# The latents' attention scores in three fp32r products of high and low parts

**Trace summary.** The page is one execution under the profiler, slowest core; times in us unless marked ns, Lnnn a source line. Parts: engine busy times, 40 slices in busy tenths (PEclk is TensorE's granted clock), DMA queues, the critical chain, the costliest instruction groups (busy, mean ns, idle before and its releaser), DMA issues.

```text
span 207.5 us, 3090 instructions; the slowest of 8 cores (206.4 to 207.5 us)
## 1 busy us (share of the span) xinstructions
PE 178.2 (86%) x955; PEld 129.8 (63%) x955; DVE 132.1 (64%) x347; ACT 130.0 (63%) x291; POOL 127.7 (62%) x144
## 2 busy tenths in 40 slices
PE   1379798889999796999979889799869999999983
PEld 1256676568887465654665465557747788888861
DVE  3459538676566958377873667575588556666562
ACT  3069638999766568698995878841366454454451
POOL 0569974699589746069864499952024955656640
PEclk9995899999999997899999999999999999999999
DMA  5999999500000000000000000000000000000001
GB/s 117 278 272 327 321 322 331 229 0 0 5 0 0 0 3 2 0 2 0 0 3 0 0 0 3 0 2 3 0 0 0 2 3 0 0 0 0 3 0 52
DMA packets 4994, 11.82 MB, mean 57 GB/s; under 512 B 497, under 2 KB 2290, under 8 KB 4850
## 3 DMA queue, kind: packets, MB, share of 16 engines
q1 hardware_dynamic: 4258, 10.07, 15.2%
q0 software_dynamic: 144, 1.18, 1.7%
q10 hardware_dynamic: 576, 0.38, 1.1%
HBM read 11.36 MB, written 0.26 MB: 56 GB/s over the span
## 4 chain that ended last, share of the span: by engine, by line
PE 46%; ACT 16%; DVE 14%; POOL 12%; issue 6%; DMA 2%; POOLq 1%; ACTq 0%; DVEq 0%
PE bank L761 16%; PE bank L773 10%; ACT sc L1234 6%; POOL w_lo L507 4%; DVE sc L1655 4%; POOL h_lo L530 4%; PE bank L954 3%; PE bank L632 3%; DMA first<-in_first 2%; PE bank L745 2%; PE bank L870 2%; ACT sq L1196 2%; PE bank L837 2%; DVE small L1659 2%; PE bank L893 2%
## 5 line engine op out<-in xcount | busy, mean ns | idle before, releaser
L530 POOL TENSOR_TENSOR h_lo<-h,h_hi 128x512 fp32r<-128x512 f32 x38 | 48.7, 1294 | 32.1 <-ACT h_hi L1131 32.0
L507 POOL TENSOR_TENSOR w_lo<-w_raw,w_hi 128x384 fp32r<-128x384 f32 (+1 forms) x40 | 40.5, 1035 | 10.1 <-DVE g L1509 2.9
L1121 ACT ACTIVATE act_t<-bank 128x512 f32<-128x512 f32 (+2 forms) x42 | 23.9, 578 | 25.3 <-PE bank L761 25.3
L1523 DVE TENSOR_TENSOR h<-act_t,bank 128x512 f32<-128x512 f32 x36 | 24.6, 686 | 22.6 <-ACT act_t L1121 22.4
L538 POOL TENSOR_TENSOR sc<-sc,small 128x320 f32<-128x320 f32 x32 | 22.5, 724 | 16.0 <-DVE small L1666 15.6
L1131 ACT CAST h_hi<-h 128x512 fp32r<-128x512 f32 (+2 forms) x42 | 24.7, 595 | 4.3 <-DVE h L1520 2.0
L761 PE MATMUL bank<-xs_hi,w_hi 128*128 128x512 f32 (+1 forms) x68 | 26.9, 396 | 0.0
L761 PE MATMUL bank<-xs_lo,w_hi 128*128 128x512 f32 (+1 forms) x68 | 26.7, 393 | 0.0
L761 PE MATMUL bank<-xs_hi,w_lo 128*128 128x512 f32 (+1 forms) x68 | 26.7, 393 | 0.0
L1534 DVE TENSOR_TENSOR h<-h,bank 128x512 f32<-128x512 f32 x36 | 24.2, 685 | 2.9
L1234 ACT ACTIVATE sc<-sc,small,rqb 128x320 f32<-128x320 f32 x32 | 20.7, 648 | 6.2 <-DVE small L1659 6.1
(11 more groups left out here) (220 smaller groups left out, 345.4 us busy)
## 6 DMA issues: line engine op xcount, KB each, us to landing
w_raw<-in_w SPq DMA_DIRECT2D x7, 576.0 KB, 19.1
w_raw<-in_w SPq DMA_DIRECT2D x8, 384.0 KB, 8.0
sel<-in_sel POOLq DMA_DIRECT2D x1, 1152.0 KB, 12.3
wa_raw<-in_wa SPq DMA_DIRECT2D x2, 384.0 KB, 10.4
w_raw<-in_w SPq DMA_DIRECT2D x1, 573.0 KB, 23.6
x_res<-in_x SPq DMA_DIRECT2D x2, 128.0 KB, 5.3
wA<-in_wA SPq DMA_DIRECT2D x1, 256.0 KB, 3.0
wo<-in_wo SPq DMA_DIRECT2D x1, 256.0 KB, 10.1
```

Source lines behind the costliest of these rows:

```text
L507: return pool.tensor_tensor(lo[:, at:at + width], raw[:, at:at + width], hi[:, at:at + width].bitcast(F32), ALU.subtract)
L530: pool.tensor_tensor(h_lo[0:w, u % HS_BUFS, :], h32[0:w, u % H_BUFS, :], h_hi[0:w, u % HS_BUFS, :].bitcast(F32), ALU.subtract).then_inc(S. ...
L1121: act.activation(act_t[0:w, u % 2, part], a_bank(u)[0:w, part], ACT.Silu).then_inc(S.silu, 1)
L1523: ins_ = dve.tensor_tensor(h, a, b, ALU.mult)
```

**Old kernel.**

| what | value |
|---|---|
| time, median of 3 runs | 209.06 us (209.0 to 209.37) |
| the profiled execution's own time | 209.44 us |
| its span, slowest core | 207.5 us (all cores: 206.4 to 207.5) |
| TensorE matmuls, busy | 178.2 us, 86% |
| VectorE, busy | 132.1 us, 64% |
| ScalarE, busy | 130.0 us, 63% |
| GpSimd, busy | 127.7 us, 62% |
| chain that ended last | PE 46%, ACT 16%, DVE 14%, POOL 12% |

**Reference program.**

```python
x = layer_norm(x, ln_x_w, ln_x_b)                  # context, 64 rows a batch
latents = layer_norm(latents, ln_l_w, ln_l_b)      # 256 rows a batch
q = latents @ Wq
k, v = jnp.split(jnp.concatenate([x, latents], axis=1) @ Wkv, 2, axis=-1)
q, k, v = (to_heads(q), to_heads(k), to_heads(v))  # 8 heads of 64
q = l2norm(q) * q_scale
k = l2norm(k) * k_scale
sim = jnp.einsum('bhid,bhjd->bhij', q, k) * 8.0    # <- these scores
attn = jax.nn.softmax(jnp.where(full_mask, sim, max_neg), axis=-1)
out = layer_norm(jnp.einsum('bhij,bhjd->bhid', attn, v) @ Wo, ln_o_w, ln_o_b)
```

**Patch.** The turned queries and keys are kept as two fp32r tensors each, a high part that ScalarE rounds from PSUM and a low part that VectorE makes as the difference of PSUM and high part. Each score tile becomes three accumulating fp32r products per head, high by high, low by high, high by low. The first needs the high parts alone (`c_th`); the PSUM bank of a turned tile is now free when VectorE has read it, as `c_tq` and `c_tk` are counted there. The first slot's score banks change places, and `q32` and `k32` hold two tiles in place of four.

```diff
@@ -287,12 +287,13 @@
         kc32, vc32 = (sb(n, [P, INNER], scope=scope_c) for n in ("kc32", "vc32"))
         lat32 = sb("lat32", [P, TOK], scope=scope_c)
         kv_hi, kv_lo = (sb(n, [P, TOK], F32R, scope=scope_c) for n in ("kv_hi", "kv_lo"))
-        q32, k32, v32 = (sb(n, [P, TILES, INNER], scope=scope_c) for n in ("q32", "k32", "v32"))
+        q32, k32 = (sb(n, [P, 2, INNER], scope=scope_c) for n in ("q32", "k32"))
+        v32 = sb("v32", [P, TILES, INNER], scope=scope_c)
+        qc_hi, qc_lo = (sb(n, [P, 4, NT], F32R, scope=scope_c) for n in ("qc_hi", "qc_lo"))
         sq = sb("sq", [P, 2, INNER], scope=scope_c)
         ss = sb("ss", [P, 2 * TILES + 1, H1], scope=scope_c)
         rqb = sb("rqb", [P, 3, (2 * TILES + 1) * H1], scope=scope_c)
-        qcT = sb("qcT", [P, NB, 4, NT], scope=scope_c)
-        kcT = sb("kcT", [P, NB, 4, KEYS], scope=scope_c)
+        kc_hi, kc_lo = (sb(n, [P, NB, 4, KEYS], F32R, scope=scope_c) for n in ("kc_hi", "kc_lo"))
         sc = sb("sc", [P, 3, 4, KEYS], scope=scope_c)
         smalls = [sb(f"small{i}", [P, 4, 4], scope=scope_c) for i in range(3)]
         pcT = sb("pcT", [P, 2, 3, 512], scope=scope_c)
...
@@ -454,7 +455,7 @@
         PT_BANKS = (2, 3, 7)
         N_BANKS, L_BANKS = (7, 3), (1, 3)
 
-        SCORE_BANKS = {(m, t): {(0, 1): (2, 7), (1, 0): (4, 3), (4, 1): (5, 6), (5, 1): (5, 6)}.get((m, t), (0, 1)) for m in range(SLOTS) for t in range(2)}
+        SCORE_BANKS = {(m, t): {(0, 0): (2, 7), (1, 0): (4, 3), (4, 1): (5, 6), (5, 1): (5, 6)}.get((m, t), (0, 1)) for m in range(SLOTS) for t in range(2)}
 
         LAST_PT_BANKS = (0, 1, 7)
 
@@ -891,7 +892,7 @@
                     for k in (0, 1):
                         for t in range(2):
                             mm = pe.transpose(to[:, k * NT + t * P:k * NT + (t + 1) * P],
-                                              from_[:, 2 * b + t, (c + k) * P:(c + k + 1) * P], eye[:, :])
+                                              from_[:, t, (c + k) * P:(c + k + 1) * P], eye[:, :])
                 mm.then_inc(c_turned, 1)
 
             def c_out(b, groups):
@@ -905,21 +906,27 @@
             def c_scores(m, t):
 
                 b, g = divmod(m, 4)
-                pe.wait_ge(c_tq, TQ.index(("tq", b, g // 2 * 2)) + 1)
-                pe.wait_ge(c_tk, TK.index(("tk", b, g // 2 * 2)) + 1)
+                queries, keys = TQ.index(("tq", b, g // 2 * 2)) + 1, TK.index(("tk", b, g // 2 * 2)) + 1
+                pe.wait_ge(c_th, TURNS.index(("tk", b, g // 2 * 2)) + 1)
                 if m < AHEAD:
                     if (m, t) == (1, 0):
                         pe.wait_ge(c_lat, 1)
                     if (m, t) == (1, 1):
-                        pe.wait_ge(c_sm, 2)
+                        pe.wait_ge(c_sm, 4)
                 elif (m, t) == (4, 1):
                     pe.wait_ge(c_tk, len(TK))
                 else:
                     pe.wait_ge(c_sm, {(5, 0): 18, (5, 1): 20, (6, 0): 22}.get((m, t), 4 * m + 2 * t))
-                for half in range(2):
-                    part = slice(64 * half, 64 * half + 64)
-                    pe.matmul(bank[SCORE_BANKS[m, t][half]][:, 0:KEYS], qcT[part, b, g, t * P:(t + 1) * P], kcT[part, b, g, :],
-                              start=True, stop=True).then_inc(c_s, 1)
+                for n, (q, k) in enumerate(((qc_hi, kc_hi), (qc_lo, kc_hi), (qc_hi, kc_lo))):
+                    if n == 1:
+                        pe.wait_ge(c_tq, queries)
+                        pe.wait_ge(c_tk, keys)
+                    for half in range(2):
+                        part = slice(64 * half, 64 * half + 64)
+                        mm = pe.matmul(bank[SCORE_BANKS[m, t][half]][:, 0:KEYS], q[part, g, t * P:(t + 1) * P],
+                                       k[part, b, g, :], start=(n == 0), stop=(n == 2))
+                        if n == 2:
+                            mm.then_inc(c_s, 1)
 
             def c_turn_p(m, kt):
 
@@ -1172,15 +1179,15 @@
 
             def inverse_root(to, log, v, add, at, count, mul=1.0):
 
-                act.activation(log, v, ACT.Ln, scale=mul, bias=add).then_inc(c_logs, 1)
-                act.wait_ge(c_logs, at)
+                act.activation(log, v, ACT.Ln, scale=mul, bias=add).then_inc(c_roots, 1)
+                act.wait_ge(c_roots, at)
                 act.activation(to, log, ACT.Exp, scale=-0.5).then_inc(count, 1)
 
             def c_norms(b):
 
                 n0, n1 = (H1, 5 * H1) if b == 0 else (5 * H1, 9 * H1)
                 act.wait_ge(c_floor, b + 2)
-                inverse_root(rqb[:, 1, n0:n1], rqb[:, 2, n0:n1], rqb[:, 0, n0:n1], 0.0, 3 + b, c_rq)
+                inverse_root(rqb[:, 1, n0:n1], rqb[:, 2, n0:n1], rqb[:, 0, n0:n1], 0.0, 5 + b, c_rq)
 
             def c_inputs(b):
                 part = slice(b * NT, (b + 1) * NT)
@@ -1204,7 +1211,7 @@
                     if kind == "v":
                         act.copy(v32[:, t, :], from_[:, :]).then_inc(c_v, 1)
                         return
-                    act.copy((q32 if kind == "q" else k32)[:, t, :], from_[:, :]).then_inc(c_qk, 1)
+                    act.copy((q32 if kind == "q" else k32)[:, t % 2, :], from_[:, :]).then_inc(c_qk, 1)
                     if w in REST:
                         c_square(w)
                     return
@@ -1213,16 +1220,18 @@
                 _, b, c = w
                 act.wait_ge(c_turned, TURNS.index(w) + 1)
                 if w[0] == "tq":
-                    act.copy(qcT[:, b, c:c + 2, :].rearrange("p a b -> p (a b)"), from_[:, :]).then_inc(c_tq, 1)
+                    if b == 1:
+                        act.wait_ge(c_s, 16)
+                    act.copy(qc_hi[:, c:c + 2, :].rearrange("p a b -> p (a b)"), from_[:, :]).then_inc(c_th, 1)
                 elif w[0] == "tc":
                     for k in range(NB):
-                        ins_ = act.activation(kcT[:, k, :, NT:KEYS],
+                        ins_ = act.activation(kc_hi[:, k, :, NT:KEYS],
                                               from_[:, :].rearrange("p (c j) -> p c j", c=4)[:, :, k * NCTX:(k + 1) * NCTX],
                                               ACT.Copy, scale=qks[:, 0:1])
-                    ins_.then_inc(c_tk, 1)
+                    ins_.then_inc(c_th, 1)
                 else:
-                    act.activation(kcT[:, b, c:c + 2, 0:NT], from_[:, :].rearrange("p (c j) -> p c j", c=2), ACT.Copy,
-                                   scale=qks[:, 0:1]).then_inc(c_tk, 1)
+                    act.activation(kc_hi[:, b, c:c + 2, 0:NT], from_[:, :].rearrange("p (c j) -> p c j", c=2), ACT.Copy,
+                                   scale=qks[:, 0:1]).then_inc(c_th, 1)
 
             def c_exps(m, t):
                 b, g = divmod(m, 4)
@@ -1262,7 +1271,7 @@
                 for b in range(NB):
                     act.wait_ge(r_given, 4 + b)
                     part = slice(2 * b, 2 * b + 2)
-                    inverse_root(rs[:, 1, part], rs[:, 0, part], mv[:, part, 1], eps2[:, 0:1], 1 + b, c_roots,
+                    inverse_root(rs[:, 1, part], rs[:, 0, part], mv[:, part, 1], eps2[:, 0:1], 2 * b + 1, c_roots,
                                  1.0 + LN_EPS)
                 c_inputs(0)
                 act.wait_ge(c_xn, 2)
@@ -1611,10 +1620,34 @@
                    .then_inc(c_ss, 1)
 
             def c_work(w):
+                if w[0] in ("tq", "tk"):
+                    turned_low(w)
                 if w[0] == "p" and w[1] != "v":
                     n = QK_TILES.index(w)
                     dve.wait_ge(c_sq, n + 1)
                     c_sum(sum_at(w[1], w[2]), sq[:, n % 2, :])
+
+            def turned_low(w):
+
+                _, b, c = w
+                dve.wait_ge(c_th, TURNS.index(w) + 1)
+                if w[0] == "tq":
+                    dve.tensor_tensor(qc_lo[:, c:c + 2, :].rearrange("p a b -> p (a b)"), bank_of(w)[:, :],
+                                      qc_hi[:, c:c + 2, :].rearrange("p a b -> p (a b)").bitcast(F32), ALU.subtract)\
+                       .then_inc(c_tq, 1)
+                    return
+                if w[0] == "tc":
+                    for k in range(NB):
+                        to = (slice(None), k, slice(None), slice(NT, KEYS))
+                        turned = bank_of(w)[:, :].rearrange("p (c j) -> p c j", c=4)[:, :, k * NCTX:(k + 1) * NCTX]
+                        ins_ = dve.scalar_tensor_tensor(out=kc_lo[to], in0=turned, scalar=qks[:, 0:1],
+                                                        in1=kc_hi[to].bitcast(F32), op0=ALU.mult, op1=ALU.subtract)
+                    ins_.then_inc(c_tk, 1)
+                    return
+                to = (slice(None), b, slice(c, c + 2), slice(0, NT))
+                dve.scalar_tensor_tensor(out=kc_lo[to], in0=bank_of(w)[:, :].rearrange("p (c j) -> p c j", c=2),
+                                         scalar=qks[:, 0:1], in1=kc_hi[to].bitcast(F32), op0=ALU.mult,
+                                         op1=ALU.subtract).then_inc(c_tk, 1)
 
```

(26 more changed lines are left out.)

**Forecast.** The prediction took a VectorE-ScalarE relay to bound the latents' attention. Start 1.7 plus middle 1.5 less TensorE gain 0.35 made 2.85 us; with 0.5 us absorbed, 2.3 us slower, 211.4 us, range 209.3 to 213.2 us.

**Effect.** Change in run time: +1.9%.

The changed kernel takes 213.06 us, against 209.08 us: 3.98 us slower, a ratio of 1.0186 with a 95% interval of 1.0168 to 1.0204. That lies in the range (209.3 to 213.2 us), near its upper end; 2.3 us had been forecast. One of its four executions took 225.94 us, with the cores of one die at a clock of 0.82 to 0.91, and is left out of the ratio; the other three took 213.02 to 213.09 us.

What follows compares the result with a forecast made beforehand.

Steps and rivals of the forecast that it cites:

- The relay between VectorE and ScalarE bounds this stretch: In the latents' attention, about 76 to 132 us, waits between VectorE's masking and ScalarE's exponentials bind more than TensorE.
- The TensorE gain: Score pairs in the latents' attention: 0.42 us in place of 0.54 us, saving 0.12 us each, 0.35 us for three.
- The start: First sum of squares to first masking: added VectorE work outlasts its 3.17 us idle time, making masking 1.7 us later.
- Four smaller: VectorE's added list: besides eight 128x512 subtractions of about 0.69 us, four smaller ones of about 0.4 us.
- The middle: First masking to second batch's first masking: later key scaling and the keys' low parts add 1.5 us.
- Some 0.5 us absorbed: Over the whole attention: about 0.5 us of the summed 2.85 us loss would be absorbed, leaving 2.3 us.

**Why the direction was right and the size too small.**

The main cause: making the low parts on VectorE costs 3.9 us on the chain, and the cheaper score products give back at most 0.3 us. Put in alone, with plain f32 scores, the low parts took the kernel to 213.14 us (changed kernel: 213.06 us). The three products alone, without low parts, left it at 209.14 us beside 209.42 us for the kernel before, no measurable difference.

- **"The relay between VectorE and ScalarE bounds this stretch": right.** TensorE is busier than either, yet the low parts on VectorE cost the whole loss and the cheaper products alone bought nothing that can be measured.
- **The TensorE gain, forecast at 0.12 us a pair and 0.35 us in all: right a pair, too large in all.** Two pairs end in 1.15 us in place of 1.35 us, 0.10 us a pair. The two heads' halves do overlap: the products of a pair follow one another after 0.15 us, where 0.14 us had been put (0.24 us for 512 columns gives 0.15 us for 320). The stretch up to the first masking and the one after it were 0.10 us shorter each with the three products alone. In the changed kernel the gain before the first masking was nothing, as VectorE arrives there late and busy; after it, the changed kernel is 0.21 us shorter than the one with low parts and f32 scores.
- **The start, forecast at 1.7 us: too small; it is 2.43 us net.** The step that failed is VectorE's idle time ahead of the first masking, which was to take up the added work and was read as 3.17 us on one core. That core, the slowest, had TensorE at 0.50 of its clock from 82 to 84 us, and its first masking came 8.97 us after the first sum of squares; on the seven others it came after 7.50 us, and on core 1 the idle time was 1.71 us. Compared at full clock on core 1, VectorE in the changed kernel works for 5.54 us without a gap ahead of the masking, where 2.33 us of work stood: 3.21 us more, of which 1.71 us fit into the idle time and 1.50 us do not. And it begins 0.93 us later, as the query's low part waits 1.49 us for ScalarE's high part where the key scaling waited 0.56 us. That makes the 2.43 us. The list itself was over-estimated: VectorE was to be busy until 88.3 us, 10.66 us after the slowest core's first sum, and the changed kernel needs 9.93 us. The two errors partly cancelled (10.66 - 8.97 = 1.7 us, 9.93 - 7.50 = 2.43 us).
- **"Four smaller" low parts of about 0.4 us: miscounted.** VectorE has ten more instructions, eight of 128x512 and two smaller ones (0.78 us for the two).
- **The middle, forecast at 1.5 us: right in size by luck, wrong in its way.** It measured 1.39 us, by leaving out the second batch's low parts. The forecast put 1.1 us of it on a later scaling of the second batch's keys. But the scaling took 1.80 us in place of 2.61 us and ended at 113.53 us, before TensorE came to the key turns at 113.85 us. What held them was a PSUM bank: the value projections need the bank of the turned query, which VectorE now frees 0.70 us after ScalarE; on core 1 the delay against the kernel before grew there from 2.64 to 3.30 us. From the key turns to the masking it grew by 0.59 us more: 0.76 us of low part, less 0.25 us of TensorE's shorter last piece, the rest issue time. This is read from the chain; no run separates the bank from the key's low part.
- **"Some 0.5 us absorbed": it failed.** Nothing that can be seen was. With either batch's low parts left out, the other stretch kept its length to 0.03 us. Behind the first masking of the second batch the two kernels need the same, 94.2 us to the end on core 1.

The start of 2.43 us and the middle of 1.29 us make 3.72 of the 3.98 us. The other 0.3 us lie within what separates single cores before this attention (their first sums of squares come between 77.6 and 78.9 us before, and between 78.1 and 79.0 us after), and were not traced further.

How much of the start is waiting can be changed: with the key scaling put ahead of the first query low part, and the latents' low part ahead of the keys', the same work took 0.78 us less there, and the kernel 212.26 us.

The Trainium skill, "FP8 and Floating Point Precision", TensorE Precision Notes, says that a true fp32 product makes four passes through the array. The trace agrees in size: a pair of plain f32 products of 320 columns took 0.54 us and a pair of fp32r products 0.15 us, a ratio of 3.6, so three of them save only 0.1 us.

**What to carry to other kernels.**

Splitting an operand into high and low parts moves work from the engine that multiplies to the one that subtracts. Before making a product cheaper, read whether the engine that consumes it comes to it idle, and whether the one that makes the parts has idle time that is not already before a wait of the chain. A second reader of a PSUM bank delays whatever takes that bank next, even if that is unrelated work. And take the durations of a stretch from several cores: a moment of lowered clock on the one whose page is shown hid 1.5 us of one stretch here, and made an idle time of 1.71 us look like 3.17 us.

**What the runs showed of the hardware.**

- The same scaling of keys, two operations of 128x512 from SBUF to SBUF on VectorE, took 1.19 and 1.50 us in the kernel before and 1.20 and 0.68 us after. GpSimd's timeline, core 1, kernel before:

```profile
107.82 2.86 POOL L507 TENSOR_TENSOR w_lo<-w_raw,w_hi 128x384 fp32r<-128x384 f32 x2
```

  and after:

```profile
110.40 1.99 POOL L508 TENSOR_TENSOR w_lo<-w_raw,w_hi 128x384 fp32r<-128x384 f32 x2
```

  Before, both of VectorE's operations ran beside those two of GpSimd, and all were slow; after, only the first did (111.73 us, with GpSimd done at 112.39 us), and the second took 0.68 us alone. The scaling whose input is in PSUM kept its 0.41 us in both kernels. The Trainium skill, "SBUF — State Buffer", Who interferes with whom, says that a VectorE instruction with two SBUF inputs contends with a GpSimd instruction that reads SBUF; these rows agree. Here this gave back 0.8 us, off the chain.
- The granted clock of a core can fall to 0.50 for some 2 us after a short idle time of TensorE and not fall on another core with the same idle time (1.83 and 1.81 us). It cost 1.47 us of the start in the kernel before and 1.46 us in the one without the first batch's low parts. In the kernel without the second batch's low parts one core had it at the same place and lost 0.38 us (10.31 us for 9.93 us): there the first masking followed an unbroken run of VectorE from 83.10 us on, and of TensorE's slowed work only the first turn of the queries stood ahead of it.
